# Layer 4's attention: three of four adapter heads in unsplit fp32, and every second cast on ScalarE

## The edit

Heads 1 to 3 of each group of four become whole, head 0 stays split. The fp32 value table `av_w` grows to three heads a group and changes places with the fp16 pair `ahl`, which shrinks to one head a group. The fp32 probabilities get four buffers and not two, the fp16 ones two and not four. ScalarE makes the high part of every second attention unit, not of every fourth.

```diff
-PA_BUFS = 2
-AHL_BUFS = 4
+PA_BUFS = 4
+AHL_BUFS = 2
...
-        pa_t = [sel[:, n * T:(n + 1) * T].bitcast(F32) for n in range(PA_BUFS)]
+        pa_t = [sel[:, n * T:(n + 1) * T].bitcast(F32) for n in range(PA_BUFS - 1)] + [part("cwt")]
...
-        pa_hl = [sel[:, 2 * T:3 * T], cwt[:, :], hid_hi[:, :, :].rearrange("p a c -> p (a c)"),
-                 hid_lo[:, :, :].rearrange("p a c -> p (a c)")]
+        pa_hl = [hid_hi[:, :, :].rearrange("p a c -> p (a c)"), hid_lo[:, :, :].rearrange("p a c -> p (a c)")]
...
         def whole(k):
-            return k % HPG == HPG - 1
+            return k % HPG != 0
...
         def n_split(k):
-            return k // HPG * (HPG - 1) + min(k % HPG, HPG - 1)
+            return k // HPG + min(k % HPG, 1)
+
+        def whole_unit(j):
+            return j // (HPG - 1) * HPG + 1 + j % (HPG - 1)
...
         def act_casts(n):
-            return n % 4 == 3
+            return n % 2 == 1
+
+        def n_act_casts(n):
+            return n // 2
...
         def n_whole(k):
-            return k // HPG
+            return k // HPG * (HPG - 1) + max(k % HPG - 1, 0)
...
                     if act_casts(n):
-                        pool.wait_ge(a4_hia, n // 4 + 1)
+                        pool.wait_ge(a4_hia, n_act_casts(n) + 1)
                     else:
                         nc.gpsimd.tensor_copy(hl[:, 0:HALF], p).then_inc(a4_hi, 1)
-                        pool.wait_ge(a4_hi, n + 1 - n // 4)
+                        pool.wait_ge(a4_hi, n + 1 - n_act_casts(n))
...
                     if whole(k):
                         j = n_whole(k)
                         if j >= PA_BUFS:
-                            act.wait_ge(a4_apv, k + 1 - PA_BUFS * HPG)
+                            act.wait_ge(a4_apv, whole_unit(j - PA_BUFS) + 1)
...
                         j = n_split(k)
-                        if k >= AHL_BUFS + 1:
-                            act.wait_ge(a4_apv, k - AHL_BUFS)
+                        if j >= AHL_BUFS:
+                            act.wait_ge(a4_apv, (j - AHL_BUFS) * HPG + 1)
```

More of the change, by code:

```diff
@@ L310, in build @@
         v9 = part("v9").bitcast(F16).rearrange("p (a t c) -> p a t c", a=2, t=NT)
-        av_w = part("av_w").rearrange("p (t c) -> p t c", t=NT)
-        NSPLIT = L4_GROUPS * (HPG - 1)
-        ahl = region[:, 2 * R:2 * R + NT * NSPLIT * VC].bitcast(F16).rearrange("p (a t c) -> p a t c", a=2, t=NT)
+        ahl = part("av_w").bitcast(F16).rearrange("p (a t c) -> p a t c", a=2, t=NT)
+        av_w = region[:, 2 * R:2 * R + NT * L4_GROUPS * (HPG - 1) * VC].rearrange("p (t c) -> p t c", t=NT)
         mask_sb = ffbuf[:, 0:2 * T].rearrange("p (b q k) -> p b q k", b=B, q=2)
@@ L965, in adapter_values @@
                     w = avn.rearrange("p t (g c) -> p (t g) c", c=HPG * L4_DIM)
[L966 to L971, removed]
+                    part = w[:, :, 0:L4_DIM]
+                    hl = [ahl[:, a_, :, :].rearrange("p t (g c) -> p (t g) c", c=VC)[:, :, 0:L4_DIM] for a_ in range(2)]
+                    nc.gpsimd.tensor_copy(av_w[:, :, :].rearrange("p t (g h c) -> p (t g) h c", h=HPG - 1, c=VC)[:, :, :, 0:L4_DIM],
+                                          w[:, :, L4_DIM:].rearrange("p k (h d) -> p k h d", d=L4_DIM))
                     nc.gpsimd.tensor_copy(hl[0], part).then_inc(a4_piece, 1)
@@ L1613, in adapter_values @@
                     g, b = m // B, m % B
-                    vw = slice(g * VC, (g + 1) * VC)
-                    v = slice((g * (HPG - 1) + head) * VC, (g * (HPG - 1) + head + 1) * VC)
+                    vw = slice((g * (HPG - 1) + head - 1) * VC, (g * (HPG - 1) + head) * VC)
+                    v = slice(g * VC, (g + 1) * VC)
                     if whole(k):
```

## What the kernel has to compute

```python
def _L2_xattn_ref(hidden_states, attention_mask, adapter, Wq, Wk, Wv, Wo, gate):
    ...
    scores = jnp.einsum('bhqd,bhkd->bhqk', q, k) * inv_sqrt_d
    scores = scores + attention_mask
    scores = jnp.maximum(scores, jnp.finfo(scores.dtype).min)
    w = jax.nn.softmax(scores.astype(jnp.float32), axis=-1).astype(q.dtype)
    attn_output = jnp.einsum('bhqk,bhkd->bhqd', w, v)
    ...
    a_scores = jnp.einsum('bhqd,bhkd->bhqk', q, a_k) * inv_sqrt_d
    a_scores = jnp.tanh(gate) * jax.nn.softmax(a_scores.astype(jnp.float32), axis=-1).astype(q.dtype)
    attn_output = attn_output + jnp.einsum('bhqk,bhkd->bhqd', a_scores, a_v)
    ...
    return attn_output @ Wo
```

## The kernel as it stood

| what | before |
|---|---|
| device time, median of 3 runs (lowest to highest) | 1369.23 us (1365.61 to 1371.32) |
| span of the profiled execution | 1367.2 us |
| busy share of the span: PE, DVE, ACT, POOL | 79%, 79%, 56%, 54% |
| mean granted TensorE clock | 0.746 |
| granted clock, 380 to 540 us (layer 2's attention) | 0.50 |
| granted clock, 800 to 1080 us (layer 4's attention) | 0.50 |
| share of the chain that ended last: PE, DVE, POOL, ACT, DMA | 39%, 30%, 9%, 7%, 7% |

### One profiled run, no edit

How to read it: one execution, slowest core, us unless ns; L and a number is a source line. 1 busy time by engine, 2 the same in 40 slices (tenths; PEclk the granted TensorE clock), 3 DMA queues, 4 the chain that set the end, 5 groups by cost and what they waited for, 6 DMA issues and landing times.

```text
span 1367.2 us, 30738 instructions
## 1 busy us (share of the span) xinstructions
PE 1083.8 (79%) x11431; PEld 709.4 (52%) x11431; DVE 1081.2 (79%) x2447; ACT 760.6 (56%) x1506; POOL 740.3 (54%) x831
## 2 busy tenths in 40 slices
PE   5830799971699889658998558878888899996998
PEld 3520699951333223537876425555555655653565
DVE  7889577666999999688985798888889576669784
ACT  4437333331698898324443369989999442334432
POOL 5797677755101500023343379889888738671361
PEclk9955899995655555769999855555555599997999
DMA  9952355542499999327962258899899411110000
GB/s 354 404 223 89 101 129 124 130 132 66 73 183 170 175 187 179 87 55 192 227 199 83 56 102 147 156 150 152 147 150 150 89 43 47 59 47 23 24 24 31
DMA packets 401923, 176.33 MB, mean 129 GB/s; under 512 B 364912, under 2 KB 383600, under 8 KB 399344
## 3 DMA queue, kind: packets, MB, share of 16 engines
q1 hardware_dynamic: 395680, 158.80, 51.1%
q0 software_dynamic: 4800, 13.11, 3.3%
q10 hardware_dynamic: 1296, 2.48, 0.6%
HBM read 63.04 MB, written 22.81 MB: 63 GB/s over the span
## 4 chain that ended last, share of the span: by engine, by line
PE 39%; DVE 30%; POOL 9%; ACT 7%; DMA 7%; issue 6%; SPq 2%; ACTq 0%; POOLq 0%; DVEq 0%
PE s_all L1082 24%; DVE small L2572 8%; PE bank L1082 4%; POOL ffbuf L855 2%; PE s_all L1492 2%; POOL c_hi L987 2%; DVE small L2575 2%; DMA xt_hi<-c_lo 2%; PE s_all L1089 2%; PE s_all L1300 1%; POOL c_lo L987 1%; POOL c_hi L985 1%; PE bank L1300 1%; PE bank L1627 1%; ACT arena L1742 1%
## 5 line engine op out<-in xcount | busy, mean ns | idle before, releaser
L1082 PE MATMUL s_all<-xt_hi,arena 128*96 128x128 f16 (+2 forms) x1448 | 201.2, 276 | 11.3 <-DVE xt_lo L2070 5.4
L1889 ACT ACTIVATE arena<-s_all,small 128x1024 int16<-128x1024 f32 x128 | 154.1, 1204 | 19.6 <-DVE small L2575 10.1
L2572 DVE TENSOR_REDUCE small<-s_all 128x1 f32<-128x1024 f32 x128 | 155.5, 1215 | 7.3 <-PE s_all L1492 7.3
L1492 PE MATMUL s_all<-arena 32*128 32x512 f16 x256 | 130.2, 611 | 9.4 <-ACT arena L1889 4.5
L1082 PEld LDWEIGHTS s_all<-xt_hi,arena 128*128 128x128 f16 (+1 forms) x1448 | 104.5, 106 | 61.7 <-DVE xt_lo L2070 6.1
L880 POOL DMA_INDIRECT arena<-rows,slot_misc x24 | 26.2, 1093 | 184.3 <-DVE slot_misc L2216 172.0
L1089 PE MATMUL s_all<-zeros 128*128 128x512 f16 x124 | 40.1, 490 | 105.4 <-DVE moments L2055 57.1
L775 POOL TENSOR_TENSOR arena<-arena,ws_col 128x768 f16<-128x768 f32 (+1 forms) x36 | 50.4, 1399 | 134.7 <-PE bank L1082 120.1
L1082 PEld LDWEIGHTS bank<-arena 128*128 128x128 f16 x2088 | 100.3, 105 | 38.6 <-issue 14.7
L1082 PE MATMUL bank<-arena 128*128 128x9 f16 (+1 forms) x2088 | 114.5, 191 | 7.2 <-DVE arena L2420 3.3
L1557 PE MATMUL s_all<-arena 32*128 32x256 f16 x512 | 91.6, 399 | 35.7 <-DVE small L2652 32.5
(11 more groups left out here) (403 smaller groups left out, 2821.2 us busy)
## 6 DMA issues: line engine op xcount, KB each, us to landing
arena<-in_w_pairs SPq DMA_DIRECT2D x16, 1024.0 KB, 9.9
arena<-in_w_experts SPq DMA_DIRECT2D x48, 320.0 KB, 4.5
arena<-in_w_blocks SPq DMA_DIRECT2D x36, 384.0 KB, 3.0
slots<-zeros SPq DMA_DIRECT2D x1, 8064.0 KB, 31.6
outs<-xn SPq DMA_DIRECT2D x63, 128.0 KB, 2.0
arena<-in_w_attn SPq DMA_DIRECT2D x4, 512.0 KB, 10.1
arena<-arena SPq DMA_TRANSPOSE x122, 2.8
x<-in_x_in SPq DMA_DIRECT2D x2, 512.0 KB, 4.5
```

What stands on the lines that cost most here:

```text
L1082: m = nc.tensor.matmul(outp, lhs, rhs, start=(first and n == 0), stop=(last and n == len(steps) - 1), skip_group_check=True)
L1492: m = nc.tensor.matmul(bank[2 * (n % S2_BUFS) + h][:, :], turned[s][0][r:r + 32, i * P:(i + 1) * P], turned[s][1][r:r + 32, h * HALF:(h + ...
L1889: nc.scalar.activation(p2[n % P2_BUFS], s2[n % S2_BUFS], ACT.Exp, bias=small[:, 1, s * L2_UNITS + v:s * L2_UNITS + v + 1], scale=scale_g[s ...
L2572: nc.vector.tensor_reduce(small[:, 0, c:c + 1], s2[(g * L2_UNITS + v) % S2_BUFS], AX.X, ALU.max).then_inc(G[2, "chain"], 1)
```

## Measured

Run time went up by 1.3%.

| what | before | after |
|---|---|---|
| device time, median (lowest to highest), 4 runs each | 1368.24 us (1365.61 to 1371.32) | 1386.51 us (1382.14 to 1392.06) |
| ratio, 95% interval | | 1.0132 (1.0104 to 1.016) |
| span of the profiled execution | 1367.2 us | 1380.0 us |
| mean granted TensorE clock | 0.746 | 0.75 |

The change makes the kernel 18 us slower. The forecast was 1405 us, 36 us slower, with a range from 1386 to 1432: the right side, and the time just inside the range, but twice the loss (2.6% and not 1.3%).

A forecast was written before the change was run, and what follows sets the result against it. No single engine bounded layer 4's attention before; with the change TensorE would be the only bound. 1369 us, plus 23 for its longer stream and 13 for its idling, gave 1405 us, range 1386 to 1432.

The forecast's parts named there:

- the only bound: Layer 4's attention: TensorE needs 2.44 us a unit against the pace of 2.26, adding 23 us; other engines' savings become waiting.
- a whole unit at 1.54 us: TensorE's stream in layer 4's attention: a whole unit costs 1.54 us more than a split one, 0.54 plus 1.00.
- the first half, 0.54 more: First fp32 half of a whole unit on TensorE: 0.93 us where the split values took 0.39.
- the second half: Second fp32 half of a whole unit on TensorE: its iteration lasts 2.28 us, 1.00 more than a split one.
- TensorE's idling at the start of the stage and at group changes: Layer 4's attention: TensorE still idles an estimated 0.1 us a unit, which adds 13 us.
- an unbroken fp32 stream that brings the full clock: TensorE in layer 4's attention: its 2.44 us shrink below the others' work, giving 1350 us; chance of faster 0.09.
- a pace 0.15 us shorter: Within the full-clock case: GpSimd, with a quarter of a 0.6 us cast less a unit, sets the pace; 1350 us.

## Looking back

### Why the prediction had the side right and the size wrong

Layer 4's attention runs as 128 iterations, here called units. In each, TensorE also multiplies the values of one adapter head for one batch: a split one by 12 fp16 matmuls, or a whole one by fp32 matmuls in two halves, spread over two iterations. The change makes three heads of four whole, where one was.

The main cause of the loss is TensorE's own time. Three of four adapter heads in fp32 lengthen its stream in layer 4 from about 1.63 to 2.33 us a unit, more than the 2.22 us at which the units came before, and TensorE runs without a gap from 800 to 1080 us. Padding the kernel before with 0.64 us a unit of fp16 matmuls whose results go unused, and changing nothing else, made it 1.0144 times as long; the change itself measured 1.0132. Leaving half of the fp32 products out of the changed kernel took it to 0.9913. Giving the casts that had moved to ScalarE back to GpSimd left it at 1.0148.

Point by point:

- The forecast said that TensorE becomes the only bound, and that what the others save turns into waiting. Right: ScalarE, VectorE and GpSimd were 9, 35 and 20 us less busy in 200 us, and VectorE and ScalarE waited 87 us for TensorE's scores.
- It priced a whole unit at 1.54 us of TensorE more than a split one. This term was mis-sized, and is the first step that failed: it is 1.39. An iteration with split values alone takes 1.28 us; a cycle of four in the changed kernel took 9.30 us, not 9.74, and (9.30 - 4 x 1.28) / 3 = 1.39. Of the two parts of the price the first half, 0.54 more, held; the second half was read from one iteration of 2.28 us, as a place where TensorE doesn't wait, but it had 0.14 us of waiting for VectorE inside. Without the wait the same iteration takes 2.13 us in the kernel before and 2.14 in the changed one. Over 128 units, three quarters of them whole, the 0.15 us make 14 us of the forecast.
- It added 13 us, 0.1 us a unit, for TensorE's idling at the start of the stage and at group changes. This failed too: once it was the bound it did not idle. From the first to the last exponential of the attention units 300.8 us passed, and 127 intervals of 2.325 us are 295.3; the 5 us left over fit the start of the stage, before the stream closes up at 800 us.
- Not counted at all was the end of the stage. The adapter values run ten iterations behind, and after the last exponential TensorE works that backlog off. With three heads of four in fp32 this took 23.3 us and not 14.8, 8.5 more.

Together: 36 - 14 - 8 + 8.5 is about 22 us, and the stage grew by 21.8 in the two profiles; the median device time grew by 18. That the time fell inside the range was luck: without the 8.5 us that the forecast left out it would have been an estimated 1378 us, below the range.

- The way to a faster kernel that the forecast named, an unbroken fp32 stream that brings the full clock, didn't come. TensorE's records leave no gap from 800 to 1080 us, and the granted clock there was 0.50, the 1.2 GHz level, as in the kernel before, whose TensorE had 16% of the middle of the stage free. The Trainium skill (TensorE: Matmul & The Clock Gate, "What's actually happening") states that "the default state is throttled, and activity releases the throttle". By that rule the busier stream might have been given the 2.4 GHz level; here the stream grew busier, up to no gap at all, and the clock did not rise.
- On that way GpSimd would have set a pace 0.15 us shorter. With half of the fp32 products left out, and so with TensorE's stream about as long as before (an estimated 1.69 us a unit), the pace was 0.09 us shorter (2.13 us) and the time 12 us under before. So the savings on the other engines are worth little here; TensorE then waited 16.7 us in 200 for transposes of queries, and 4.5 before the change. What holds that pace was not tried.

### What to carry to other kernels

Where four engines are each near nine tenths busy, moving work to one of them is priced by adding up that one's stream for a whole period and holding it against the present pace. A saving on the other three bought little here: 12 us of 1370 with TensorE's stream about as long as before, and nothing with two heads of four whole. Read such a price from an iteration in which the engine demonstrably doesn't wait: check that each instruction starts as close behind its neighbour as anywhere else, since a wait of 0.14 us hid under matmuls that still ran. And the engine that became the bound stopped idling (no gap in 200 us here, 3 us in 200 in the padded kernel), so hardly any idle time was to be added to its stream, but the backlog that it worked off at the end of the stage was.

### What the runs showed of the hardware

An fp32 matmul of 128 x 128 weights and 9 columns is dear for its size. In the changed kernel, at a granted clock of 0.50, two of them, four records, fill 0.85 us (929.90 to 930.75), 0.43 us each; twelve fp16 matmuls of the same shape fill 0.40 us (930.75 to 931.15), 0.033 us each. That is 13 times, where the split way needs three fp16 products for one fp32. A record of a load differs by less: 326 ns mean for fp32 and 107 for fp16 in the two lines below, from the whole run (busy us, mean ns | idle before, releaser). Many of them overlap, and an fp32 matmul has two: 768 records for 384 matmuls.

```profile
L1631 PEld LDWEIGHTS bank<-arena 128*128 128x128 f32 x768 | 173.3, 326 | 0.8 <-issue 0.8
...
L1086 PEld LDWEIGHTS bank<-arena 128*128 128x128 f16 x1320 | 76.6, 107 | 34.3 <-issue 17.2
```

The Trainium skill (TensorE: Matmul & The Clock Gate, "Weight-path perf modes — Fast Weight Load (FWL) and DoubleRow") states that the fast weight load is on for full 128-column weights that are not fp32. This trace agrees in direction: a load's record lasts 326 ns in fp32 and 107 in fp16. How the 13 times divide between the loads and the products was not tried.
